# Edge slots by half tiles of 64 nodes, with the high and low parts of P stacked in one product

**Profiler page.** One profiled execution on the slowest core, in us unless ns is written; L12 is line 12 of the kernel. 1 busy time (PEld: TensorE's weight loads), 2 busy tenths in 40 slices (PEclk: granted clock), 3 DMA queues, 4 the chain that ended last, 5 costly groups with the idle time before them and its releaser, 6 DMA issues. The chain is left out here.

```text
span 909.7 us, 17602 instructions
## 1 busy us (share of the span) xinstructions
PE 853.0 (94%) x4164; PEld 671.0 (74%) x4165; DVE 628.5 (69%) x1716; ACT 652.2 (72%) x1444; POOL 600.6 (66%) x615
## 2 busy tenths in 40 slices
PE   9988998989998999998999999989999999999997
PEld 5446776767676766766676667668888999999996
DVE  6947788878877787877887777646884555544453
ACT  4427898889998998998999999735555555555553
POOL 2227777777777777777777777359404577776864
PEclk9998999999999999999999999979999999999999
DMA  8557878878788788787887888609862444443544
GB/s 249 174 162 226 254 244 239 247 238 246 238 244 239 244 238 243 243 245 236 238 246 234 240 231 264 147 30 259 274 166 47 64 67 77 72 76 66 80 69 49
DMA packets 90979, 169.29 MB, mean 186 GB/s; under 512 B 17608, under 2 KB 56910, under 8 KB 90840
## 3 DMA queue, kind: packets, MB, share of 16 engines
q0 software_dynamic: 43696, 122.35, 49.5%
q1 hardware_dynamic: 46232, 44.79, 17.0%
q10 hardware_dynamic: 944, 0.92, 0.3%
HBM read 146.98 MB, written 21.43 MB: 185 GB/s over the span
## 5 line engine op out<-in xcount | busy, mean ns | idle before, releaser
L984 POOL DMA_INDIRECT gath<-q_rows,idx_t x408 | 389.9, 956 | 137.0 <-issue 90.8
L1039 DVE SCALAR_TENSOR_TENSOR h_lo<-bank,h_hi 128x512 fp32r<-128x512 f32 x327 | 222.0, 685 | 82.3 <-ACT h_hi L1206 81.1
L1206 ACT ACTIVATE h_hi<-bank 128x512 fp32r<-128x512 f32 x327 | 194.2, 596 | 28.3 <-PE agg_ps L1400 14.2
L1190 ACT ACTIVATE bank<-gath 128x512 f32<-128x512 f32 x327 | 198.0, 606 | 19.9 <-DMA gath<-q_rows,idx_t 18.8
L1345 PE MATMUL bank<-p_hi,ohT 128*128 x327 | 138.2, 423 | 32.2 <-ACT bank L1190 19.0
L1399 PE MATMUL agg_ps<-h_hi,oh 128*128 128x512 f32 x408 | 162.8, 399 | 4.7 <-DVE h_lo L1039 4.7
L1400 PE MATMUL agg_ps<-h_lo,oh 128*128 128x512 f32 x408 | 162.3, 398 | 0.0
L1346 PE MATMUL bank<-p_lo,ohT 128*128 x327 | 129.3, 396 | 0.0
L1345 PEld LDWEIGHTS bank<-p_hi,ohT 128*128 128x128 f32 x327 | 61.9, 189 | 79.4 <-issue 67.7
L1962 POOL DMA_INDIRECT out<-y_out,sca_i x56 | 91.9, 1642 | 41.8 <-issue 16.2
L2066 PE MATMUL bank<-tokT,fw_now 128*128 128x128 f32 x896 | 109.3, 275 | 0.8 <-ACT tokT L2022 0.8
(11 more groups left out here) (286 smaller groups left out, 1241.4 us busy)
## 6 DMA issues: line engine op xcount, KB each, us to landing
rows_sb<-rel_blocks SPq DMA_DIRECT2D x102, 128.0 KB, 4.3
fw<-in_L_ffn_W SPq DMA_DIRECT2D x16, 512.0 KB, 5.3
gath<-q_rows,idx_t POOLq DMA_INDIRECT x408, 4.4
q_rows<-q_buf SPq DMA_DIRECT2D x25, 256.0 KB, 2.7
out<-x_all SPq DMA_DIRECT2D x28, 128.0 KB, 4.3
x_all<-in_x SPq DMA_DIRECT2D x25, 128.0 KB, 2.6
xm_rows<-xt SPq DMA_DIRECT2D x25, 128.0 KB, 3.8
x_all<-in_x SPq DMA_DIRECT2D x2, 640.0 KB, 10.5
```

What stands on the lines that cost most here:

```text
L984: pool.indirect_dma_start(out=gath[:, j % RING, :], out_offset=None, in_=q_rows[:, :], in_offset=bass.IndirectOffsetOnAxis(ap=idx_t[:, j:j ...
L1039: dve.scalar_tensor_tensor(out=h_lo[:, j % LO_RING, :], in0=z_of(slot0, j), scalar=0.0, in1=h_hi[:, j % HI_RING, :].bitcast(F32), op0=ALU. ...
L1190: actv.activation(z_of(slot0, j), gath[:, j % RING, :], ACT.Copy).then_inc(s_seed, 1)
L1206: actv.activation(h_hi[:, j % HI_RING, :], z_of(slot0, j), ACT.Relu).then_inc(s_hi, 1)
```

**Timings so far.**

| what | value |
|---|---|
| time, median of 3 (lowest to highest) | 909.36 us (909.26 to 911.07) |
| the profiled execution's own time, and its span | 911.81 us, 909.7 us |
| busy over the span: TensorE, ScalarE, VectorE, GpSimd | 853.0, 652.2, 628.5, 600.6 us |
| gathers of Q rows, L984 | 408, mean 956 ns each |
| expanding products, L1345 and L1346 (of those with the bank's name) | mean 423 and 396 ns |
| summing products, L1399 and L1400 | mean 399 and 398 ns |
| seed and relu on ScalarE, L1190 and L1206 | mean 606 and 596 ns |
| low part on VectorE, L1039 | mean 685 ns |
| granted TensorE clock, mean | 0.988 |

**Task.**

```python
xn  = layernorm(x)                                # x: 3125 x 256
feat = concat([xn[dst], xn[src] - xn[dst]], -1)   # 50000 x 512
h   = relu(feat @ W1 + b1)                        # hidden 512
msg = h @ W2 + b2                                 # 256
x   = x + segment_sum(msg, dst) / (degree + 1e-8)
x   = x + ffn(layernorm(x))                       # 8 experts, top 2
```

**Change tried.** A slot now belongs to a half tile of 64 nodes (49 of them in place of 25 tiles), and there are 424 slots in place of 408. For a half tile the high parts of 64 rows of P and their low parts lie stacked on the 128 partitions, and the one-hot matrix has a one in each half, so that one product adds both. The sum over edges still goes to tiles of 128 nodes and is moved out when a tile ends. The tables of counts have 64 columns in place of 32.

```diff
-    NS = ceil_div(EB + ceil_div(2 * NT, 3), GROUP) * GROUP
+    HN = P // 2
+    NHALF = ceil_div(N, HN)
+    NH = 2 * NT
+    TAB = 64
+    NS = ceil_div(EB + ceil_div(2 * NHALF, 3), GROUP) * GROUP
...
                 def first_table():
...
-                    then(dve.tensor_scalar(ttmp[:], ttab[:], float(P), None, ALU.mult))
+                    then(dve.tensor_scalar(ttmp[:], ttab[:], float(HN), None, ALU.mult))
+                    then(dve.tensor_copy(tile_i[:, :], ttab[:]))
+                    now()
+                    then(dve.tensor_scalar(tile_i[:, :], tile_i[:, :], 1, None, ALU.arith_shift_right))
+                    now()
+                    then(dve.tensor_copy(tbase[:, :], tile_i[:, :]))
+                    now()
+                    then(dve.tensor_scalar(tbase[:, :], tbase[:, :], float(P), None, ALU.mult))
                     now()
                     dve.wait_ge(s_cast, 6)
                     for c in range(SC):
                         then(dve.tensor_scalar(rel_rows[:, c, :], dst_rows[:, c, :], ttmp[:, c:c + 1], None, ALU.subtract))
+                        then(dve.tensor_scalar(rel_in[:, c, :], dst_rows[:, c, :], tbase[:, c:c + 1], None, ALU.subtract))
                     then(dve.tensor_scalar(pass_no[:], pass_no[:], 1.0, None, ALU.add))
+                    now()
+                    then(dve.scalar_tensor_tensor(out=rel_out, in0=rel_rows, scalar=float(1 - HN), in1=rel_rows, op0=ALU.add, op1=ALU.mult))
+                    now()
+                    then(dve.tensor_scalar(rel_out, rel_out, 0.0, 8.0, ALU.max, ALU.mult))
+                    now()
+                    then(dve.tensor_tensor(rel_in, rel_in, rel_out, ALU.add))
                     now()
                     dve.sem_inc(s_table, 1)
...
-                    dve.tensor_scalar(ohT[:, q % 2, :, :].rearrange("p g e -> p (g e)"), rel_all[q % REL_RING], slot_no[:, 0:1],
+                    dve.tensor_scalar(ohT[:, q % 2, :, :].rearrange("p g e -> p (g e)"), rel_all[q % REL_RING], half_no[:, 0:1],
                                       None, ALU.is_equal).then_inc(s_ohT, 1)
...
+                def take_low(even, odd, full):
+
+                    dve.tensor_tensor(even[UPPER, :], full[LOWER, :], even[LOWER, :].bitcast(F32), ALU.subtract)
+                    return dve.tensor_tensor(odd[LOWER, :], full[UPPER, :], odd[UPPER, :].bitcast(F32), ALU.subtract)
...
-                    dve.tensor_tensor(half_of(p_lo, m), half_bank(m), half_of(p_hi, m).bitcast(F32), ALU.subtract).then_inc(s_lo, 1)
+                    take_low(half_of(m, 0), half_of(m, 1), half_bank(m)).then_inc(s_lo, 1)
...
+                def take_high(even, odd, full):
+
+                    actv.activation(even[LOWER, :], full[LOWER, :], ACT.Copy)
+                    return actv.activation(odd[UPPER, :], full[UPPER, :], ACT.Copy)
...
-                    actv.activation(half_of(p_hi, m), half_bank(m), ACT.Copy).then_inc(s_hi, 1)
+                    take_high(half_of(m, 0), half_of(m, 1), half_bank(m)).then_inc(s_hi, 1)
...
-                    with actv.If(nxt > cur):
-                        par = actv.snap(cur % 2)
+                    with actv.If(nxt > cur + 1 - cur % 2):
+                        tile = actv.snap(cur // 2)
+                        par = actv.snap(tile % 2)
...
-                def expand(slot0, j, tile):
+                def expand(slot0, j, half):
...
-                    pe.matmul(z, w, p_hi[:, tile, :], start=False, stop=True, skip_group_check=True)
-                    pe.matmul(z, w, p_lo[:, tile, :], start=False, stop=True, skip_group_check=True).then_inc(s_exp, 1)
+                    pe.matmul(z, w, p_st[:, half, :], start=False, stop=True, skip_group_check=True).then_inc(s_exp, 1)
```

More of the change, by code:

```diff
@@ L134, in build @@
         slot_no = sb("slot_no", [P, SC])
+        half_no = sb("half_no", [P, 1])
         valid = sb("valid", [P, NT])
@@ L159, in build @@
         high_ctx = ExitStack()
-        p_hi = sb("p_hi", [P, NT, H], F32R, high_ctx)
+        p_st = sb("p_st", [P, NH, H], F32R, high_ctx)
         high_ctx.close()
@@ L164, in build @@
         edge_ctx = ExitStack()
+        sb("p_rest", [P, NH - NT, H], F32R, edge_ctx)
         idx_t = sb("idx_t", [P, SC * P], I32, edge_ctx)
@@ L182, in build @@
         q_buf = sb("q_buf", [P, Q_RING, H], F32, a_ctx)
-        first_ok = whole("first_ok", [P, 32], F32, a_ctx)
-        too_soon = whole("too_soon", [P, 32], F32, a_ctx)
+        first_ok = whole("first_ok", [P, TAB], F32, a_ctx)
+        too_soon = whole("too_soon", [P, TAB], F32, a_ctx)
         soonest = whole("soonest", [P, 1], F32, a_ctx)
-        too_short = whole("too_short", [P, 32], F32, a_ctx)
+        too_short = whole("too_short", [P, TAB], F32, a_ctx)
         shortest = whole("shortest", [P, 1], F32, a_ctx)
@@ L195, in build @@
         row_first = whole("row_first", [P, 1], F32, a_ctx)
-        first_lt = whole("first_lt", [P, 32], F32, a_ctx)
+        first_lt = whole("first_lt", [P, TAB], F32, a_ctx)
         row_f = whole("row_f", [P, 1], F32, a_ctx)
@@ L201, in build @@
         start_col = whole("start_col", [P, 1], F32, a_ctx)
[L202 to L209, removed]
-        past_last = whole("past_last", [P, SC], F32, a_ctx)
[L211 to L214, removed]
+        limit = whole("limit", [P, NHALF], F32, a_ctx)
+        cnt = whole("cnt", [P, TAB], F32, a_ctx)
+        start_f = whole("start_f", [P, TAB], F32, a_ctx)
+        last_i = whole("last_i", [P, TAB], I32, a_ctx)
+        last_f = whole("last_f", [P, TAB], F32, a_ctx)
+        cumA = whole("cumA", [P, TAB], F32, a_ctx)
+        cumB = whole("cumB", [P, TAB], F32, a_ctx)
+        nslot = whole("nslot", [P, TAB], F32, a_ctx)
+        past_last = whole("past_last", [P, SC], F32, a_ctx)
+        shift = whole("shift", [P, TAB], F32, a_ctx)
+        dshift = whole("dshift", [P, TAB], F32, a_ctx)
+        msk = whole("msk", [P, SC, NHALF - 1], F32, a_ctx)
+        msk2 = whole("msk2", [P, SC, NHALF - 1], F32, a_ctx)
+        tile_i = whole("tile_i", [P, SC], I32, a_ctx)
+        tbase = whole("tbase", [P, SC], F32, a_ctx)
         esort = whole("esort", [P, SC], F32, a_ctx)
@@ L228, in build @@
         zero_r = sb("zero_r", [P, P], F32R, b_ctx)
-        tile_hot = sb("tile_hot", [P, 2 * NT + 2], F32R, b_ctx)
+        tile_hot = sb("tile_hot", [P, 2 * NH + 2], F32R, b_ctx)
         tile4_i = sb("tile4_i", [SC, P], U16, b_ctx)
@@ L233, in build @@
         tile_f = sb("tile_f", [NG, GROUP], F32, b_ctx)
-        down_nt = sb("down_nt", [P, NT + 1], F32, b_ctx)
+        down_nt = sb("down_nt", [P, NH + 1], F32, b_ctx)
         COUNTED_AT = NS - RING // 2
         group_cnt = gath[0:NG, COUNTED_AT % RING, :]
-        group_col = gath[0:NG, COUNTED_AT % RING + 1, 0:GROUP * (NT + 1)].rearrange("p (k t) -> p k t", k=GROUP)
+        group_col = gath[0:NG, COUNTED_AT % RING + 1, 0:GROUP * (NH + 1)].rearrange("p (k t) -> p k t", k=GROUP)
         rel_rows = gath[:, RING - 1, :].rearrange("p (c e) -> p c e", c=SC)
+        rel_in = gath[:, RING - 3, :].rearrange("p (c e) -> p c e", c=SC)
+        rel_out = gath[:, RING - 4, :].rearrange("p (c e) -> p c e", c=SC)
         rel_b = gath[:, RING - 2, 0:SC * P // 2].bitcast(BF16).rearrange("p (c e) -> p c e", c=SC)
@@ L449, in _ @@
                 pool.wait_ge(s_bc, 2)
-                pool.memset(tile_hot[:, NT:NT + 1].bitcast(F32), 1.0).then_inc(s_bc, 1)
+                pool.memset(tile_hot[:, NH:NH + 1].bitcast(F32), 1.0).then_inc(s_bc, 1)
                 pool.memset(group_hot[:].bitcast(F32), 0.0).then_inc(s_bc, 1)
-                pool.iota(down_nt[:], pattern=[[-1, NT + 1]], base=NT, channel_multiplier=0,
+                pool.iota(down_nt[:], pattern=[[-1, NH + 1]], base=NH, channel_multiplier=0,
                           allow_small_or_imprecise_dtypes=True).then_inc(s_bc, 1)
@@ L457, in _ @@
                 pool.wait_ge(s_index, 1)
-                pool.indirect_dma_start(out=edge_i[0:NT, :], out_offset=None, in_=dst_lines,
-                                        in_offset=bass.IndirectOffsetOnAxis(ap=row_i[0:NT, :], axis=0)).then_inc(s_edge, 16)
+                pool.indirect_dma_start(out=edge_i[0:NHALF, :], out_offset=None, in_=dst_lines,
+                                        in_offset=bass.IndirectOffsetOnAxis(ap=row_i[0:NHALF, :], axis=0)).then_inc(s_edge, 16)
                 pool.wait_ge(s_dst, 16)
@@ L467, in _ @@
                 pool.wait_ge(s_edge, 16)
-                pool.tensor_copy(edge_f[0:NT, :], edge_i[0:NT, :]).then_inc(s_cast, 1)
+                pool.tensor_copy(edge_f[0:NHALF, :], edge_i[0:NHALF, :]).then_inc(s_cast, 1)
                 pool.wait_ge(s_blocks, 64)
@@ L524, in count_firsts @@
                     now()
-                    dve.tensor_scalar(first_lt[0:ER, 0:NT], limit[0:ER, :], row_first[0:ER, :], None, ALU.is_gt).then_inc(s_cnt, 1)
+                    dve.tensor_scalar(first_lt[0:ER, 0:NHALF], limit[0:ER, :], row_first[0:ER, :], None, ALU.is_gt).then_inc(s_cnt, 1)
```

(117 more changed lines are left out.)

30 lines of the change are left out of this document (15 added, 15 removed).

**Outcome.** New time over old: 1.0249, so slower.

The changed kernel takes 932.18 us (median of 9 runs, 929.42 to 936.74), the kernel before 909.93 us (median of 10 runs taken along with them, 908.40 to 912.86). The ratio is 1.0249, with a 95% interval of 1.0224 to 1.0273: slower, by about 22 us. The profiled execution of the changed kernel has a span of 928.5 us, 18.8 us more than the profiled one of before.

A forecast was written before the change was run, and what follows sets the result against it. The prediction took GpSimd's queue of gathers to bound the edge stage at 1.260 us a slot. It summed +20.2 us for gathers, +4 ahead and -3 behind to +21 us, forecasting 930 us, range 924 to 936.

The forecast's parts named there:

- GpSimd sets the pace: Edge stage: GpSimd's queue of gathers runs at its floor of 1.25 to 1.26 us a slot; its 0.30 us gaps cannot shrink.
- the removed product isn't on the path: Edge stage, TensorE: dropping one 512-column product of about 0.4 us a slot leaves the pace unchanged.
- +20.2 us for 16 gathers: Edge stage, GpSimd: 16 added slots, each with a gather at 1.260 us, add 20.2 us on the path.
- +4 us ahead of the stage: Before the first gather: VectorE's longer first table delays the last Q tile and so the gathers, estimated +4 us.
- -3 us behind the last gather: End of the edge stage: the backlog drains faster because TensorE is lighter, -3 us.
- ScalarE has room for the added copies: Edge stage: ScalarE can take its 50 or so extra copies, as its waits on TensorE shrink.
- The strongest way to the other side: Edge stage: gaps are back-pressure, ScalarE sets 1.19 us a slot, 505 against 514, kernel about 904 us; faster overall given 3%.

**Why the prediction was right.**

I forecast 930 us (924 to 936) against 909.36 us; the changed kernel takes 932.18 us. The main cause of the slowdown is the 16 added slots: each needs one more gather on GpSimd, whose queue was already full at 1.26 us a gather. The kernel before with only its slots raised from 408 to 424 (and padding that reads different rows) takes 931.43 us, ratio 1.0222 (1.0196 to 1.0247), against 1.0249 (1.0224 to 1.0273) for the whole change. The forecast was a sum of +21 us: 20.2 for the added gathers, 4 ahead of the stage, -3 behind it. In the two profiled executions, which lie 18.8 us apart where the medians lie 22 apart, its terms measured +22.2, +3.75 and -6.1, with -1.1 in the stages behind; so the errors of the terms partly cancelled.

- **That GpSimd sets the pace although it is the engine with the lowest busy share of the three (75.7 us of 100).** Right. What showed it ahead of time was that the idle gap between gathers was 0.30 us at every one of them, named as a wait or not. In the changed kernel it still is, and the seed that a gather has to wait for had ended at least 10.6 us earlier. When every fourth gather was moved to SyncE, GpSimd's gaps before gathers that waited for a seed grew to 1.20 us, the kernel before fell from 911.12 to 899.26 us (ratio 0.9862), and the changed one from 932.18 to 924.61 us. The size of the slowdown alone would not show it: ScalarE, the next limit, needs 1.240 us a slot and would have charged about as much (16 x 1.240 = 19.8 us).
- **That the removed product isn't on the path.** Right. With one of the two expanding products left out and the 408 slots kept, the kernel takes 908.65 us against 911.12 us (ratio 0.9979, 0.9960 to 0.9998), and the gathers keep their spacing of 1.261 us. A product on every slot was worth about 2 us in all, and none of it in the spacing.
- **+20.2 us for 16 gathers.** The right size: from the first to the last gather the stage grew by 22.2 us, from 407 intervals of 1.260 us to 423 of 1.265. The 2 us beyond the forecast are the 0.005 us by which the mean interval grew; with 424 slots and nothing else of the change it was 1.265 us (all padding reading one row) and 1.269 us (256 rows), so the rest of the change is not needed for it.
- **+4 us ahead of the stage, for VectorE's longer first table.** Right in size, by luck in part: the first gather came 3.75 us later, but the 4 us were meant for the table alone. The table held up TensorE's transposes by 2.2 us (53.54 to 55.74 us). The rest came on TensorE, which had been idle 2.0 us before them and then took 1.08 us for four transposes that took 0.60, and 4.27 us for eight products that took 3.60; the granted clock from 56 to 60 us was 0.60 on average, between its levels of 1.2 and 2.4 GHz, where the kernel before had 1.00 in its stretch of the same work. I had not counted on that second part.
- **-3 us behind the last gather, as TensorE is lighter.** Right in sign, but only half of what came: 16.84 us in place of 22.96. Up to ScalarE's last seed it is 7.26 us in place of 9.77; with one product left out and nothing else it was 8.09, so the lighter TensorE does help there. From the last seed to the last relus it is 3.12 us in place of 5.67, and this isn't TensorE's doing: it is 5.72 with one product and 408 slots, and 3.24 with two products and 424 slots. With 408 slots a tile's sum is moved out and its bank cleared between the two, with 424 it is not; I had not counted on that. The last 1.06 us (6.46 in place of 7.52) come and go without the change: in the two kernels with two products and 424 slots, which differ only in their padding, it is 7.51 and 6.50. What they come from stays open.
- **That ScalarE has room for the added copies.** Right, with little to spare, and for more than the reason given, which was that its waits on TensorE shrink. From 400 to 500 us it is busy 94.26 us of 100. From 110 to 560 us its busy time grew from 408.3 to 420.9 us, while its waits behind TensorE's summing products fell from 16.8 to 10.7 us and its waits for gathers to land from 12.3 to 3.7. With a quarter of the gathers moved to SyncE the changed kernel's slots pass every 1.240 us, the kernel before's every 1.226.
- **The strongest way to the other side, a pace of 1.19 us set by ScalarE alone, 904 us.** It did not come: even with a quarter of the gathers moved to SyncE the slots needed 1.240 us, as ScalarE still waited 9.6 us behind TensorE's summing products from 110 to 560 us, and that kernel takes 924.61 us.

The Trainium skill (Perfetto Trace Analysis, "DMA Optimizations") advises to balance transfers over the engines that can issue them where descriptor generation is the bottleneck. The trace agrees in direction, with 12 us less for the kernel before (899.26 in place of 911.12 us) when SyncE took a quarter of them; SyncE's were plain transfers of rows in order, so this is a measure of the limit and not a version to use.

**What to carry to other kernels.**

An engine that shows 76% busy can be the one that sets the pace: look at the gaps between its instructions, and if every gap has the same length, whatever releaser is named, as the 0.30 us here, the gap is no wait and the queue is full. Then count what a change does to the number of instructions in that queue before counting what it takes off the other engines. And when two limits lie within 3% of each other, as the gathers and ScalarE do here, relief of a third engine is worth next to nothing (about 2 us for TensorE's product) and relief of the first is worth no more than the distance to the second (12 us and 8 us when a quarter of the gathers was moved).

**What the hardware showed that was not expected.**

- Gathers whose 128 indices all name the same row land late: a median of 9.8 us and up to 18.5 us among the last 24 of the kernel with 424 slots, against 4.5 us (up to 6.7) when only the padding's row numbers were spread over 256 rows. The delay grows from one such gather to the next; with 16 slots of padding less, in the kernel before, none landed later than 7.3 us. GpSimd's own time for them stayed at 0.95 us, so the queue doesn't show it; the kernel took 936.72 us with the one, 931.43 us with the other.
- Lighter work on TensorE came with a lower granted clock: 0.988 on average in the kernel before, 0.964 in the changed one, and 0.965 with one product left out, where nothing else had changed. From 400 to 500 us the changed kernel had 0.95 with TensorE 83.1 us busy, the kernel before 1.00 with 92.1 us. The summing products of the high part took 441 ns in the mean in the changed kernel, 399 in the kernel before. So part of the time that a removed product would free is taken back, which costs nothing here because TensorE is not the limit.
